# Queries and keys projected straight into transposed form, with the rotary step there

**Trace summary.** One profiled execution on the slowest core, in us unless ns is written; L12 is line 12 of the kernel. 1 busy time (PEld: TensorE's weight loads), 2 busy tenths in 40 slices (PEclk: granted clock), 3 DMA queues, 4 the chain that ended last, 5 costly groups with the idle time before them and its releaser, 6 DMA issues.

```text
span 618.9 us, 10478 instructions
## 1 busy us (share of the span) xinstructions
PE 517.9 (84%) x2724; PEld 177.0 (29%) x2724; DVE 452.4 (73%) x1037; ACT 393.2 (64%) x773; POOL 250.7 (41%) x452
## 2 busy tenths in 40 slices
PE   0453999799979998999889897999889995999862
PEld 0121233233323332333223232333323331322211
DVE  6674879587988797768957598869957784788214
ACT  8343149386958684678837585768747683667750
POOL 6010266215753665345723465346723543011300
PEclk9999999799999998899979899999969996999995
DMA  5016102600161015100350015100440026000000
GB/s 159 1 34 143 27 3 53 153 2 1 35 146 27 20 36 128 45 19 11 92 107 19 6 35 131 44 18 19 96 96 19 2 59 147 13 9 1 6 14 17
DMA packets 21685, 30.84 MB, mean 50 GB/s; under 512 B 4333, under 2 KB 19321, under 8 KB 19321
## 3 DMA queue, kind: packets, MB, share of 16 engines
q1 hardware_dynamic: 21624, 30.13, 20.3%
HBM read 21.34 MB, written 8.39 MB: 48 GB/s over the span
## 4 chain that ended last, share of the span: by engine, by line
PE 54%; DMA 11%; DVE 9%; POOL 8%; issue 7%; ACT 6%; SPq 4%; POOLq 0%; ACTq 0%; DVEq 0%
PE sc L1120 15%; PE ot L1133 14%; PE st L1109 12%; DMA feat_k<-parts_k 8%; PE misc L1074 4%; DMA parts_k<-qkparts_k 3%; SPq L333 3%; DVE negmax L908 2%; ACT probs L639 2%; PE misc L1055 2%; PE misc L1098 2%; POOL rstd_f L404 2%; SPq L335 1%; PE misc L1073 1%; POOL qkparts_k L496 1%
## 5 line engine op out<-in xcount | busy, mean ns | idle before, releaser
L908 DVE TENSOR_REDUCE negmax<-sc 128x1 f32<-128x512 f32 x512 | 331.9, 681 | 106.6 <-PE sc L1120 106.2
L639 ACT ACTIVATE probs<-st 128x512 f32<-128x512 f32 x512 | 273.4, 606 | 127.1 <-PE st L1109 126.4
L1120 PE MATMUL sc<-feat_k,feat_q 96*128 96x512 bf16 x512 | 197.8, 411 | 38.6 <-DMA feat_k<-parts_k 23.9
L1109 PE MATMUL st<-feat_q,feat_k 99*128 99x512 bf16 x512 | 162.1, 395 | 2.9 <-ACT probs L639 2.2
L1133 PE MATMUL ot<-probs,vfeat 128*32 128x512 f32 x1024 | 143.2, 634 | 1.0 <-ACT probs L639 1.0
L1120 PEld LDWEIGHTS sc<-feat_k,feat_q 96*128 96x128 bf16 x512 | 51.2, 100 | 208.7 <-DVE negmax L908 127.4
L1109 PEld LDWEIGHTS st<-feat_q,feat_k 99*128 99x128 bf16 x512 | 50.7, 100 | 71.2 <-ACT probs L639 38.8
L467 POOL TENSOR_TENSOR cosd<-qkv,rope 128x256 f32<-128x256 f32 x28 | 20.4, 728 | 57.6 <-ACT qkv L602 57.5
L404 POOL TENSOR_TENSOR rstd_pj<-ve_pj,nhalf 128x4 f32<-128x4 f32 x8 | 8.3, 1038 | 75.2 <-DVE nm_pj L779 75.2
L446 POOL TENSOR_SCALAR maxparts<-negmax 128x16 bf16<-128x16 f32 x32 | 8.3, 258 | 67.9 <-DVE negmax L908 67.9
L1040 PE MATMUL misc<-identb,xq_f 128*128 128x128 bf16 x64 | 6.9, 236 | 28.9 <-DVE xq_f L842 28.3
(11 more groups left out here) (143 smaller groups left out, 529.0 us busy)
## 6 DMA issues: line engine op xcount, KB each, us to landing
feat_q<-parts_q SPq DMA_DIRECT2D x48, 192.0 KB
feat_k<-parts_k SPq DMA_DIRECT2D x48, 192.0 KB
parts_q<-qkparts_q SPq DMA_DIRECT2D x24, 128.0 KB, 2.3
parts_k<-qkparts_k SPq DMA_DIRECT2D x24, 128.0 KB, 2.3
xres<-in_L_attn_x_dram SPq DMA_DIRECT2D x8, 256.0 KB, 5.1
out_dram<-xres SPq DMA_DIRECT2D x8, 256.0 KB, 2.3
feat_q<-maxrows SPq DMA_DIRECT2D x32, 12.0 KB
wload<-in_L_ffn_weight_dram SPq DMA_DIRECT2D x1, 64.0 KB, 2.4
```

The costliest lines, as they stand in the source:

```text
L639: nc.scalar.activation(probs[:, s % US, j * S:(j + 1) * S], st[:, bank(2 * s + j), :], ACT.Exp, scale=SCALE).then_inc(exp_done, 1)
L908: nc.vector.tensor_reduce(negmax[:, g, j:j + 1], sc[:, bank(16 * g + j), :], AX.X, ALU.max, negate=True).then_inc(sc_maxed, 1)
L1109: nc.tensor.matmul(st[:, bank(2 * s + j), :], feat["k"][par][0:MROWS, h, kb * P:(kb + 1) * P], feat["q"][par][0:MROWS, h, :], start=True, ...
L1120: nc.tensor.matmul(sc[:, bank(16 * g + j), :], feat["q"][par][0:SROWS, h, t * P:(t + 1) * P], feat["k"][par][0:SROWS, h, :], start=True, s ...
```

**Old kernel.**

| | before |
|---|---|
| time, median of 3 (lowest to highest) | 618.61 us (614.98 to 618.71) |
| profiled execution, its time / its span | 620.8 us / 618.9 us |
| mean granted clock of TensorE | 0.944 |
| PE busy | 517.9 us (84%) |
| DVE busy | 452.4 us (73%) |
| ACT busy | 393.2 us (64%) |
| POOL busy | 250.7 us (41%) |

**Reference program.**

```python
B, S, D, H = 8, 512, 128, 16          # HD = 8
x = x + 0.5 * ffn(layernorm(x))
h = layernorm(x)
q, k, v = (h @ w.T + b for w, b in ((wq, bq), (wk, bk), (wv, bv)))   # per head [S, 8]
q, k = rope(q), rope(k)               # pairs (2i, 2i+1) turned by position
x = x + softmax(q @ k.T / sqrt(8)) @ v
x = x + 0.5 * ffn(layernorm(x))
# ffn(y): y and weight in blocks of 32 rounded to 4-bit floats with power-of-two scales,
#         then y_q @ w_q.T + bias
```

**Patch.** Queries and keys are no longer projected as rows of tokens, given their rope and then transposed. The weights are transposed once at the start, each of the two also with the outputs of each pair swapped, so that four products of 512 columns give queries, swapped queries, keys and swapped keys with the features on the partitions. ScalarE adds the bias as it copies each to SBUF (for batch 0 VectorE reads PSUM and adds it itself), GpSimd multiplies each with a transposed table of cosines or signed sines (ropeT, built at the start) and adds the two. Values are projected apart, four products of 128 columns, and ScalarE copies them straight into place. The bias products of the projection of values and of the feed-forward layers are made in one product of 512 columns instead of four. The steps of the projection's table are new: the last split of the queries and keys moves from step 42 to 36 and 37, the write from 41 to 37 and the load from 44 to 40. The small DMA of the maxima is issued by ScalarE, one step later than SyncE did. At the start 17 DMAs of constants are awaited instead of 9; VectorE no longer splits the biases there.

```diff
-PROJ = dict(stats=20, rstd=21, norm=23, turn=25, qkv=(27, 30, 31, 35), rope=(28, 31, 34, 35), turnqk=(38, 39),
-            rest=(39, 39), mid=(41, 41), low=(42, 42), write=41, load=44, putv=(31, 31, 35, 37))
+PROJ = dict(stats=20, rstd=21, norm=23, turn=25, qk=(27, 29, 30, 31), rope=(28, 30, 31, 32), high=(32, 34),
+            rest=(34, 35), mid=(35, 36), low=(36, 37), write=37, load=40, v=35)
 FFN2 = dict(stats=7, rstd=9, norm=11, amax=13, scale=16, expo=16, quant=19, turn=22, mul=23, store=29)
-MAX = dict(split=1, turn=2, copy=2, load=2)
+MAX = dict(split=1, turn=2, copy=2, load=3)
...
+            sp.dma_start(rope[:, :, :, :], rope_in).then_inc(consts_loaded, 16)
+            for src, i in ((wq, 0), (wk, 2)):
                 sp.dma_start(wload[:, i, :], src).then_inc(consts_loaded, 16)
-            for i, src in enumerate((bq, bk, bv, bias)):
+                for e in range(2):
...
+            for src, i in ((bq, 0), (bk, 2)):
+                sp.dma_start(biascol[:, i:i + 1], src.unsqueeze(1)).then_inc(consts_loaded, 16)
+                pairs = src.rearrange("(i e o) -> i e o", e=2, o=1)
+                for e in range(2):
+                    sp.dma_start(biascol[e:P:2, i + 1:i + 2], pairs[:, 1 - e, :], allow_slow_non_contiguous=True).then_inc(consts_loaded, 16)
...
-            def rotate(b, t):
-
-                k = T * b + t
-                pool.wait_ge(qk_ready, k + 1)
-                if after(2 * b):
-                    pool.wait_ge(qk_turned, 2 * b)
-                v = qkv[:, t, 0:2 * D].rearrange("p (n i e) -> p n i e", i=HD // 2, e=2)
-                c = cosd[:, :].rearrange("p (n d) -> p n d", d=HD)
-                s2 = sind[:, :].rearrange("p (n i e) -> p n i e", i=HD // 2, e=2)
-                n = 2 * H
-                if after(4 * k):
-                    pool.wait_ge(rope_step, 4 * k)
-                nc.gpsimd.tensor_tensor(c, qkv[:, t, 0:2 * D].rearrange("p (n d) -> p n d", d=HD),
-                                        rope[:, t, 0, :].unsqueeze(1).broadcast_to([P, n, HD]), ALU.mult).then_inc(rope_step, 1)
-                for e in range(2):
-                    table = rope[:, t, 1, :].rearrange("p (i e) -> p i e", e=2)[:, :, e]
-                    nc.gpsimd.tensor_tensor(s2[:, :, :, e], v[:, :, :, 1 - e],
-                                            table.unsqueeze(1).broadcast_to([P, n, HD // 2]), ALU.mult).then_inc(rope_step, 1)
-                if after(4 * k + 3):
-                    pool.wait_ge(rope_step, 4 * k + 3)
-                nc.gpsimd.tensor_tensor(roped[:, t, :], cosd[:, :], sind[:, :], ALU.add).then_inc(rope_step, 1)
-
-            def put_v(b, par, t):
-
-                pool.wait_ge(qk_ready, T * b + t + 1)
-                if after(16 * (b - 2) + 13 + t):
-                    pool.wait_ge(pv_done, 16 * (b - 2) + 13 + t)
-                gate(pool)
-                nc.gpsimd.tensor_copy(vfeat[par][:, t, :, 0:HD], qkv[:, t, 2 * D:3 * D].rearrange("p (h d) -> p h d", d=HD)
-                                      ).then_inc(v_ready, 1)
+            def rotate(b, j):
+
+                i, swapped = j // 2, j % 2
+                if known(b) and b == 1 and j == 0:
+                    pool.wait_ge(init_act, TABLES)
+                pool.wait_ge(qk_pre, 4 * (b - 1) + j + 1)
+                nc.gpsimd.tensor_tensor(qkpre[:, j, :], qkpre[:, j, :], ropeT[:, swapped, :], ALU.mult).then_inc(rope_step, 1)
+                if swapped:
+                    pool.wait_ge(rope_step, 6 * b + 3 * i + 2)
+                    pool.wait_ge(qk_rest, 2 * (b - 1) + i + 1)
+                    nc.gpsimd.tensor_tensor(qkT[i][:, :], qkpre[:, j - 1, :], qkpre[:, j, :], ALU.add).then_inc(rope_step, 1)
...
-            def copy_qkv(b, t):
-                act.wait_ge(qkv_done, T * b + t + 1)
-                if after(16 * (b - 1) + 4 * t + 3):
-                    act.wait_ge(rope_step, 16 * (b - 1) + 4 * t + 3)
-                if after(T * (b - 1) + t + 1):
-                    act.wait_ge(v_ready, T * (b - 1) + t + 1)
-                nc.scalar.copy(qkv[:, t, :], qkv_bank(b, t)[:, 0:3 * D]).then_inc(qk_ready, 1)
-
-            def copy_qkT(b, i):
-                act.wait_ge(qk_turned, 2 * b + i + 1)
-                if after(2 * (b - 1) + i + 1):
-                    act.wait_ge(qk_rest, 2 * (b - 1) + i + 1)
-                nc.scalar.copy(qkT[i][:, :], qk_bank(b, i)[:, :]).then_inc(qk_high, 1)
+            def copy_qk(b, j):
+
+                act.wait_ge(qk_done, 4 * b + j + 1)
+                act.wait_ge(rope_step, 6 * (b - 1) + 3 * (j // 2 + 1))
+                nc.scalar.activation(qkpre[:, j, :], qk_bank(b, j), ACT.Identity, bias=biascol[:, j:j + 1]).then_inc(qk_pre, 1)
+
+            def copy_v(b, par):
+
+                act.wait_ge(v_done, b + 1)
+                if known(b) and b < 2:
+                    act.wait_ge(init_pool, FILLS)
+                if after(16 * (b - 1)):
+                    act.wait_ge(pv_done, 16 * (b - 1))
+                nc.scalar.copy(vfeat[par][:, :, :, 0:HD], misc[:, :].rearrange("p (t h d) -> p t h d", t=T, d=HD)
+                               ).then_inc(v_ready, 1)
+
+            def high(b, i):
+
+                act.wait_ge(rope_step, 6 * b + 3 * i + 3)
                 if after(96 * b):
                     act.wait_ge(parts_out, 96 * b)
-                nc.scalar.copy(qkparts[i][:, 0, :], qk_bank(b, i)[:, :]).then_inc(qk_high, 1)
+                nc.scalar.copy(qkparts[i][:, 0, :], qkT[i][:, :]).then_inc(qk_high, 1)
...
+            def load_max_rows(b, par, g):
+
+                act.wait_ge(max_rows, G * b + g + 1)
+                act.dma_start(feat["q"][par][SROWS:SROWS + PARTS, UH * g:UH * (g + 1), :]
+                              .rearrange("a h (t q) -> a (h t) q", q=P), maxrows[:, g % 2, :]).then_inc(max_loaded[g % 2], 16)
...
+            def rotate(b, j):
+
+                i, swapped = j // 2, j % 2
+                dve.wait_ge(qk_done, 4 * b + j + 1)
+                if j == 0:
+                    dve.wait_ge(init_act, TABLES)
+                nc.vector.scalar_tensor_tensor(out=qkpre[:, j, :], in0=qk_bank(b, j), scalar=biascol[:, j:j + 1],
+                                               in1=ropeT[:, swapped, :], op0=ALU.add, op1=ALU.mult).then_inc(rope_step, 1)
+                if swapped:
+                    dve.wait_ge(rope_step, 6 * b + 3 * i + 2)
+                    nc.vector.tensor_tensor(qkT[i][:, :], qkpre[:, j - 1, :], qkpre[:, j, :], ALU.add).then_inc(rope_step, 1)
 
...
-            def project(b, t):
-                pe.wait_ge(xnT_ready, b + 1)
-                if known(b) and b == 0 and t == 0:
-                    pe.wait_ge(init_vec, BIAS_STEPS)
+            def project(b, j):
+
+                if j == 0:
+                    pe.wait_ge(xnT_ready, b + 1)
                 if not (known(b) and b == 0):
-                    misc_free((qk_ready, T * b + t + 1))
-                o = qkv_bank(b, t)[:, 0:3 * D]
-                nc.tensor.matmul(o, ones3[:, :], bias3[:, 0:3 * D], start=True, stop=False)
-                nc.tensor.matmul(o, xnT[:, t * P:(t + 1) * P], wqkvT[:, :], start=False, stop=True).then_inc(qkv_done, 1)
-
-            def turn_qk(b, i):
-                pe.wait_ge(rope_step, 16 * b + 16)
-                if qk_bank(b, i) is misc:
-                    misc_free((qk_high, 4 * b + 2 * i + 2))
+                    misc_free((qk_pre, 4 * (b - 1) + j + 1))
+                nc.tensor.matmul(qk_bank(b, j), wqkT[:, j * D:(j + 1) * D], xnT[:, :], start=True, stop=True).then_inc(qk_done, 1)
+
+            def project_v(b):
+
+                misc_free((v_ready, b + 1))
+                nc.tensor.matmul(misc[:, :], ones3[:, :], bias3[:, 0:D].unsqueeze(1).broadcast_to([PARTS, T, D]),
+                                 start=True, stop=False)
                 for t in range(T):
-                    ins = nc.tensor.transpose(qk_bank(b, i)[:, t * P:(t + 1) * P], roped[:, t, i * D:(i + 1) * D], ident[:, :])
-                ins.then_inc(qk_turned, 1)
+                    ins = nc.tensor.matmul(misc[:, t * D:(t + 1) * D], xnT[:, t * P:(t + 1) * P], wvT[:, :], start=False, stop=t == T - 1)
...
+                nc.tensor.matmul(misc[:, :], ones3[:, :], bias3[:, D:2 * D].unsqueeze(1).broadcast_to([PARTS, T, D]),
+                                 start=True, stop=False)
                 for t in range(T):
                     o = misc[:, t * D:(t + 1) * D]
-                    nc.tensor.matmul(o, ones3[:, :], bias3[:, 3 * D:4 * D], start=True, stop=False)
                     for part in range(PARTS):
                         ins = nc.tensor.matmul(o, bufs[n]["xqT"][:, t * P:(t + 1) * P], w3[:, part, :], start=False,
-                                               stop=part == PARTS - 1)
```

More of the change, by code:

```diff
@@ L99, in macaron_kernel @@
         rope = sb("rope", [P, T, 2, HD])
-        wload = sb("wload", [P, 4, D])
-        wqkvT = sb("wqkvT", [P, 3 * D])
+        ropeT = sb("ropeT", [P, 2, S])
+        wload = sb("wload", [P, 6, D])
```

(121 more changed lines are left out.)

63 lines of the change are left out of this document (11 added, 52 removed).

**Outcome.** New time over old: 0.9577, so faster.

| | before | after |
|---|---|---|
| median | 618.22 us (4 runs, 614.98 to 618.71) | 591.28 us (4 runs, 589.87 to 601.42) |
| ratio, 95% interval | | 0.9577 (0.9524 to 0.963) |
| profiled execution, its span | 620.8 us, 618.9 us | 590.53 us, 588.5 us |
| PE busy / span less PE busy | 517.9 / 101.0 us | 487.7 / 100.8 us |
| DVE, ACT, POOL busy | 452.4, 393.2, 250.7 us | 438.6, 398.7, 230.9 us |

The kernel became 27 us faster; forecast were 30.6 us (588 us, range 577 to 603).

The account below looks back on a forecast made before the run. The prediction took TensorE (PE) to bound the kernel almost everywhere, stopping at batch boundaries. From 618.6 us it took 39 (21 for waits, 18 for clock) and added 8 given back: 588 us, 8 in 10 between 577 and 603.

Parts of the forecast that it names:

- The features would come 8 to 10 us earlier: At seven batch boundaries, features due 8 to 10 us earlier would end TensorE's waits of about 3 us: about 21 us.
- The first wait, in the fill: The first of eight feature waits, 3.0 us each, belongs to filling the pipeline and was expected to stay.
- The clock behind each gap would come back: The slow clock behind six batch-boundary gaps, costing TensorE about 3 us each, would go: about 18 us.
- TensorE's own work would stay nearly even: Projections costing 1.5 us more a batch would be nearly offset on TensorE by transposes and bias products that go.
- An f32 piece of 512 columns: One f32 projection product on TensorE, 512 columns instead of 384, expected to cost about 770 ns, eight pieces a batch.
- 8 us would be given back: ScalarE's 32 issues of the maxima, 0.77 us each, and longer constant loading at the start would together cost 8 us.
- The strongest way to the other side: ScalarE held 25 us by issues, GpSimd's rope and the single PSUM bank delaying projections: 625 us; slower was given 0.05.

**Why the time fell by 27 us, and what the prediction had right and wrong.**

The main cause of the measured gain is that the features of a batch are ready in time. Before, their loads began 9.5 to 11.4 us ahead of a batch's first scores at the seven batch ends (304.21 and 314.49 us at one), after, 16.1 to 21.1 us ahead (280.75 and 301.82 us at the same one), and the wait of the first scores for them falls from 23.9 to 1.0 us over the eight batches. With only the splits of queries and keys, their write and their load put back to the old steps the changed kernel took 625.5 us against 591.3, so the steps are worth 34 us, net of the new waits for the maxima that come with them. In that pair of profiles 16.4 us of it are TensorE's idle time and 13.7 us busy time of the same matmuls at a lower granted clock, both in the steady part (from the first to the last transposed score), and 4.7 us lie in the fill ahead of it.

Point by point:

- *The features would come 8 to 10 us earlier, and seven waits of 3 us, 21 us, would go.* Right: against the scores the loads begin 8.4 us earlier on average (18.5 us ahead where it was 10.1), and all seven waits went, which had 19.3 us in all. The first wait, in the fill, which was expected to stay, fell from 4.6 to 1.0 us as well.
- *The clock behind each gap would come back, 18 us.* Near in size, and right in the main as to the mechanism. The scores, transposed scores and value products, the same number of instructions before and after, take 487.1 us of busy time instead of 503.1 (190.4 + 157.1 + 139.6 against 197.8 + 162.1 + 143.2), 16 us less. Not every dip went: behind the new gap at 296.8 us the granted clock is 0.51 for 7 us. And not every dip began at a feature gap: before, the clock was 0.50 from 243.0 us on, while the gap of that batch, 0.97 us long, ended at 246.5. The Trainium skill, "TensorE: Matmul & The Clock Gate", section "What's actually happening", says that the throttled state is the default and activity releases it, to 2.4 GHz from 1.2 GHz. The traces agree: 1.00 in long dense stretches, about half of it behind some of the gaps, and a mean that rounds to 1.00 over the whole steady part of the one kernel without a long wait at the batch ends.
- *TensorE's own work would stay nearly even, as dearer projections are offset by transposes and bias products that go.* This step failed. It counted the product of the bias as a small credit to the projections and left out that it is made sixteen times in the feed-forward layers. There the sixteen matmuls of a batch took 1.79 us and the thirteen of now take 1.16 us. Put into the kernel before alone, the single bias product took 9 us off (609.6 us, ratio 0.9867, 0.9841 to 0.9894); its steady part has 13.4 us less busy time, some 5 of them from the clock. Taken out of the changed kernel it cost 11.6 us between the two profiled executions. The projections were mis-sized too. An f32 piece of 512 columns, put at 770 ns, took 633 ns, and the separate products of the values, 9.3 us, were not counted. Together with their bias products and the transposes of queries and keys the groups of the projections take 49.9 us where they took 57.0.
- *8 us would be given back, by ScalarE's issue of the maxima's DMA and by the longer loading of constants.* This step failed in cause and size. The constants came later (13.0 us of waiting for 7.8), but the fill as a whole is not longer: the first transposed score starts at 81.6 us instead of 83.9. What the constants cost in it was not isolated. ScalarE's issue was not the main cost either: the waits for exponentials are 6.0 us with it and 4.3 us with SyncE's issue in its place. What was given back is the collision that the earlier feature loads brought: the 12 KB of the maxima now travel beside twelve loads of 192 KB and take 8.4 to 9.9 us at five batch ends, where the transposed scores wait 10.6 us for them in all, with the clock at half behind three of the five gaps. By the semaphore events the same DMA takes 2.2 to 2.8 us at the 25 units without such loads, and 6.3 us or more at the seven with them. With the maxima's DMA issued ahead of the feature loads, and by SyncE, the kernel took 576.7 us (ratio to before 0.9343); with SyncE still but behind the loads, 609.5 us. A second new wait, 8.4 us more for the split of the maxima, stands behind the last rope step in GpSimd's order; with that step one later the wait fell from 12.7 to 5.3 us, but the time was left undecided.
- The predicted sum, 618.6 - 39 + 8 = 588 us, lay 3 us from the measured time partly by luck, because the two failed steps cancel: TensorE is busy for 30.2 us less in the profiled pair, and with 16 of them for the clock some 14 us of less work were not counted, while the new waits are 22.8 us (10.6 + 8.4 + 3.8) where 8 us were allowed for everything.
- *The strongest way to the other side, that the stall would only move, 625 us.* It moved in part: TensorE's idle time over the span is 100.8 us against 101.0. It took the busy time, through clock and work, to make the kernel faster.

The earlier steps and the single bias product, each measured alone, add up to more than the gain (34 and 9 to 12 us for 27), so the rest of the change must cost time. With the splits, the write and the load at the old steps and the single bias product in place the changed kernel took 625.5 us, where the kernel before with that product took 609.6. The two steady parts differ by 13.8 us, 11.4 of them idle time; the wait for the split of the maxima is 13.1 us against 3.9, 9.2 us more. What the projection into transposed form is worth by itself was not isolated and stays open.

The Trainium skill, "DMA: Bandwidth & Descriptors", section "Issuing engines are not separate DMA queues", says that DMAs started by ScalarE, SyncE or GpSimd run on the same 16 DMA engines and interleave, whichever engine started them. The traces agree as far as they show it: the maxima's DMA took 8.4 to 9.9 us beside the feature loads when ScalarE issued it and 8.3 to 9.3 us when SyncE issued it behind them.

**What to carry to other kernels.**

When a large transfer is moved earlier, look at which small, urgent transfer it will then run beside, and issue that one first; here another issuing engine did not keep it from being slowed. A wait that repeats at each stage costs its length and, behind some of the gaps, a lower clock, so price both, and look for the wait that comes next. Count a small repeated instruction, such as a bias product, over every place in which the diff changes it, and not only where the title points.

**What the runs showed of the hardware that was not expected.**

- A DMA of 12 KB takes 8.4 to 9.9 us from issue to landing while twelve of 192 KB are under way. Issued about 1 us ahead of them it is not slowed: its last semaphore event comes 2.2 to 2.4 us after the issue at all seven batch ends.
- The length of one gap did not tell whether the clock fell. The granted clock was about half for 7 us behind a gap of 2.90 us before, and behind one of 2.23 us in the kernel after; behind one of 1.55 us at 109.7 us it stayed at 1.00. Yet before, it fell at 243.0 us, ahead of a gap of 0.97 us (in the two windows the granted clock is the third number from the end):

```profile
...
246.54 0.60 PE L1120 MATMUL sc<-feat_k,feat_q 96*128 96x512 bf16 x1 [0.97 <-DMA feat_k<-parts_k]
...
236.00:243.00 7.00, 6.00 (x37) 2.33 (x37) 7.00 (x18) 3.73 (x7) 4.56 (x5) 1.00 0.56 131
243.00:253.30 10.30, 9.33 (x33) 2.38 (x33) 4.43 (x8) 3.09 (x7) 4.54 (x7) 0.50 0.64 147
...
```

- A bias product of 3 rows costs TensorE 0.39 us with 512 columns and 0.22 to 0.23 us with 128, and the products after it pack closer: twelve take 0.84 us in a row, where three took 0.34 us between two bias products.
